# One core: row-table fill in the first block, weight products in the preparation, last routing reordered, inverse and recurrence in one block

### Which function is being tuned?

```python
x = x + L0_attn(ln(x))   # 4 sequences of 512 tokens, 128 wide
#   k = kr/|kr|; S = a*(S - b*(S k)k^T) + b*v k^T; o = (q^T S)*gate; out = o @ Wo + bo
x = x + L0_ffn(ln(x))    # 8 experts, the best one of each token, 128 -> 512 -> 128
x = x + L1_attn(ln(x), context)   # 8 heads of 128, 512 keys of width 96
#   kh = context @ Wk, vh = context @ Wv; softmax(scaled qh kh^T) vh @ Wout + bout
x = x + L1_ffn(ln(x))    # 8 experts, the best two of each token, gelu-gated
```

### What does the change do?

The nine fills move from SyncE's program of block 2 to the end of its program of block 1, behind waits for the loads of that block. The blocks of inverse and recurrence become one: each engine runs its inverse program and then its recurrence program, and TensorE waits on three new semaphores between them. The first eight units of `KeyValues` (all transposes and products) go through bank 7 and run between the steps of the preparation, two for each chunk. In block 4 the update of the running counts is split off (`count`) and comes later, the moments of chunk 2 move to the block before, those of chunk 3 forward, and the remaining 16 units are spread anew.

```diff
     def room(self, u):
-        return self.bank[1 + u % self.DEPTH]
+        return self.bank[7] if u < self.PRODUCTS else self.bank[1 + u % self.DEPTH]
     def tensor(self, pe, lo, hi):
...
-            if u >= self.DEPTH:
-                pe.wait_ge(self.s_out, u - self.DEPTH + 1)
+            if u:
+                pe.wait_ge(self.s_out, u if u <= self.PRODUCTS else max(u - self.DEPTH + 1, self.PRODUCTS))
...
         dve.tensor_copy(self.plan_i[:, lo:hi], self.pos[:, lo:hi]).then_inc(self.s_plan, 1)
+
+    def count(self, dve, r):
         dve.wait_ge(self.s_tot, r + 1)
-        dve.tensor_tensor(self.cum[:, :], self.cum[:, :], total, ALU.add).then_inc(self.s_cum, 1)
+        dve.tensor_tensor(self.cum[:, :], self.cum[:, :], self.total, ALU.add).then_inc(self.s_cum, 1)
         dve.wait_ge(self.s_cum, r + 1)
...  block 1, sync
                 keyvals.sync(sp)
+                sp.wait_ge(s_fillz, 2)
+                sp.wait_ge(s_x1, 16)
+                sp.wait_ge(s_wp, 64)
+                sp.wait_ge(keyvals.s_w, 16 * 5)
+                fill_rows(sp, fills[0])
...  block 2, sync
-                @block.sync
-                def _(sp):
-                    sp.wait_ge(s_fillz, 2)
-                    fill_rows(sp, fills[0])
...  preparation, tensor (scalar alike, with keyvals.scalar)
                               start=True, stop=True).then_inc(q_lt, 1)
+                    keyvals.tensor(pe, 2 * g, 2 * g + 1)
...
                     last.then_inc(q_at, 1)
+                    keyvals.tensor(pe, 2 * g + 1, 2 * g + 2)
                 for g in range(CHUNKS):
                     pe.wait_ge(d_r0, g + 1)
                     pe.wait_ge(a_lt, CHUNKS)
+                    if g == 0:
+                        pe.wait_ge(keyvals.s_out, keyvals.PRODUCTS)
...  recurrence, tensor
+                    inverse_tensor(pe)
+                    def inverted(g):
+                        pe.wait_ge(d_ri, g + 1)
+                        pe.wait_ge(a_ri, g + 1)
...
+                    inverted(0)
                     update(0)
+                    inverted(1)
                     zt(1)
+                    inverted(CHUNKS - 1)
+                    pe.wait_ge(p_ek, CHUNKS)
...  recurrence, vector
+                    rounds.moments(dve, 2)
                     g = CHUNKS - 1
                     dve.wait_ge(c_out, CHUNKS)
...  block 4, vector
                     rounds.choose(dve, 1)
-                    rounds.moments(dve, 2)
+                    rounds.moments(dve, 3)
                     rounds.gates(dve, 1)
                     rounds.place(dve, 1)
-                    rounds.moments(dve, 3)
                     rounds.seeds(dve, 2)
...
                     rounds.normalize_dve(dve, 3)
+                    rounds.count(dve, 1)
                     rounds.choose(dve, 2)
                     rounds.gates(dve, 2)
                     rounds.place(dve, 2)
+                    rounds.count(dve, 2)
...  block 4, tensor
-                    keyvals.tensor(pe, 0, 4)
+                    keyvals.tensor(pe, k, k + 3)          # k = 8
                     rounds.rank(pe, 1)
-                    keyvals.tensor(pe, 4, 10)
+                    keyvals.tensor(pe, k + 3, k + 7)
                     pe.wait_ge(rounds.s_row, 3)
                     rounds.turn(pe, 2)
-                    keyvals.tensor(pe, 10, 11)
...
-                    keyvals.tensor(pe, 11, 12)
                     rounds.router(pe, 2, 3)
-                    keyvals.tensor(pe, 12, 14)
+                    keyvals.tensor(pe, k + 7, k + 9)
                     rounds.rank(pe, 2)
-                    keyvals.tensor(pe, 14, keyvals.UNITS)
+                    keyvals.tensor(pe, k + 9, keyvals.UNITS)
...  block 4, scalar
-                    keyvals.scalar(act, 0, 9)
+                    keyvals.scalar(act, k, k + 6)
                     rounds.normalize_act(act, 2, 2)
```

More of the change, by code:

```diff
@@ L139, in place @@
         self.wout = sb("kv_wout", [P, HEADS, P])
-    def place_products(self, sb):
         self.wkT = sb("kv_wkT", [P, HEADS, CTX])
@@ L344, in place @@
         n = hi - lo
-        within, total = self.places(r)[1:]
+        within = self.places(r)[1]
         base, one = self.base[:, lo:hi, :], self.one[:, lo:hi, :]
@@ L680, in build @@
             a_r = sem("b_ar")
+            d_ri = sem("b_dri")
+            a_ri = sem("b_ari")
+            p_ek = sem("b_pek")
             KTb = s2("KTb", [P, 4, P])
             kbTb = s2("kbTb", [P, 4, P])
[L684 to L692, removed]
-                @block.sync
-                def _(sp):
-                    sp.wait_ge(s_fillz, 2)
-                    fill_rows(sp, fills[0])
-                @block.vector
-                def _(dve):
-                    for g in range(CHUNKS):
[L703 to L707, removed]
-                    for g in range(CHUNKS):
[L709 to L716, removed]
-                        if g:
[L719 to L740, removed]
@@ new lines, in grp, with col, kv, inverse_vector @@
+            def grp(t, g):
+                return t[:, 4 * g:4 * g + 4, :]
+            def col(t, g):
+                return last_col(t[:, 4 * g:4 * g + 4], P)
+            def kv(g, c):
+                return kvqg[:, 4 * g:4 * g + 4, c, :]
+            def inverse_vector(dve):
+                for g in range(CHUNKS):
+                    dve.tensor_tensor(kv(g, 0), kv(g, 0), col(rn, g), ALU.mult).then_inc(d_kn, 1)
+                    dve.wait_ge(d_kn, g + 1)
+                    dve.tensor_tensor(grp(kb, g), kv(g, 0), col(beta, g), ALU.mult).then_inc(d_kb, 1)
+                    dve.tensor_tensor(kv(g, 1), kv(g, 1), col(beta, g), ALU.mult).then_inc(d_kb, 1)
+                dve.tensor_tensor(bd[:, :], beta[:, :], dec[:, 0, :], ALU.mult).then_inc(d_kn, 1)
+                for g in range(CHUNKS):
+                    dve.wait_ge(q_tr, 5 * g + 3)
+                    dve.tensor_copy(grp(QT, g), quad(bank[2][:, :])).then_inc(d_ev, 1)
+                    dve.wait_ge(q_tr, 5 * g + 5)
+                    dve.tensor_copy(grp(gateT, g), quad(bank[4][:, :])).then_inc(d_ev, 1)
+                    dve.wait_ge(q_at, g + 1)
+                    dve.wait_ge(p_dt, g + 1)
+                    dve.tensor_tensor(grp(AT, g), quad(bank[6][:, :]), grp(DT, g), ALU.mult).then_inc(d_at, 1)
+                    dve.wait_ge(d_at, g + 1)
+                    if g:
+                        dve.wait_ge(d_r0, g)
+                    dve.tensor_tensor(t_a[:, :, :], grp(AT, g), mid_col(C[:, PAIRS, :], 4), ALU.mult).then_inc(d_c, 1)
+                    dve.wait_ge(d_c, g + 1)
+                    for h in HALVES:
+                        last = dve.tensor_tensor(grp(RB, g)[h, :, :], mid_col(C[h, IDENT, h], 4), t_a[h, :, h], ALU.subtract)
+                    last.then_inc(d_r0, 1)
+                chain.run(dve, dve.tensor_tensor(X[:, :, :], X[:, :, :], mid_col(bo_b[:, :], TILES), ALU.add))
+                for lv in range(1, last_lv):
+                    for g in range(CHUNKS):
+                        dve.wait_ge(q_y, lv * 4 + g + 1 - 4)
+                        dve.tensor_tensor(grp(TB, g), grp(TB, g), quad(bank[4 + g][:, 0:4 * H]), ALU.subtract).then_inc(d_t, 1)
+                    if lv <= CHUNKS:
+                        g = lv - 1
+                        dve.wait_ge(d_kn, CHUNKS + 1)
+                        dve.tensor_tensor(grp(bgK, g), kv(g, 0), col(bd, g), ALU.mult)
+                    else:
+                        keyvals.spread(dve)
+                dve.memset(RI[H:P, :, 0:H], 0.0)
+                dve.wait_ge(a_r, last_lv * 4)
+                for g in range(CHUNKS):
+                    dve.tensor_copy(grp(RI, g)[0:H, :, 0:H], grp(RB, g)[0:H, :, :])
+                for g in range(CHUNKS):
+                    dve.wait_ge(q_y, last_lv * 4 + g + 1 - 4)
+                    dve.tensor_scalar(grp(RI, g)[0:H, :, H:P], quad(bank[4 + g][0:H, 0:4 * H]), -1.0, None,
+                                      ALU.mult).then_inc(d_ri, 1)
@@ new lines, in inverse_gpsimd @@
+            def inverse_gpsimd(pool):
+                for g in range(CHUNKS):
+                    pool.tensor_tensor(grp(rla, g), mid_col(C[:, TRI_INC, :], 4), col(la, g), ALU.mult).then_inc(p_el, 1)
+                    pool.tensor_tensor(grp(gQ, g), kv(g, 2), last_col(dec[:, 0, 4 * g:4 * g + 4], P), ALU.mult).then_inc(p_el, 1)
+                    pool.wait_ge(a_lt, g + 1)
+                    pool.tensor_tensor(grp(DT, g), grp(DT, g), mid_col(C[:, TRI_INC, :], 4), ALU.mult).then_inc(p_dt, 1)
+                pool.wait_ge(q_lt, CHUNKS)
+                for lv in range(1, last_lv):
+                    for g in range(CHUNKS):
+                        pool.wait_ge(d_at, g + 1)
+                        pool.wait_ge(q_x, lv * 4 + (g + 1 - 4))
+                        pool.tensor_tensor(grp(AM, g), grp(AT, g),
+                                           mid_col(C[:, PAIRS + lv, :], 4),
+                                           ALU.mult).then_inc(p_am, 1)
```

(203 more changed lines are left out.)

### Where does the old version spend its time?

One profiled execution on the slowest core, in us unless ns is written; L12 is line 12 of the kernel. 1 busy time (PEld: TensorE's weight loads), 2 busy tenths in 40 slices (PEclk: granted clock), 3 DMA queues, 4 the chain that ended last, 5 costly groups with the idle time before them and its releaser, 6 DMA issues.

```text
span 695.0 us, 16715 instructions
## 1 busy us (share of the span) xinstructions
PE 608.0 (87%) x5008; PEld 511.6 (74%) x5008; DVE 424.1 (61%) x1575; ACT 337.8 (49%) x890; POOL 177.9 (26%) x256
## 2 busy tenths in 40 slices
PE   3967599989969919999999999999999989999990
PEld 2546599987469906777787777778777779989990
DVE  6489625564336627966767676766667756634443
ACT  1653245334424405565555555555555546555650
POOL 0045564103426510000202010110202033634441
PEclk9979889997989969999999999999999999999996
DMA  7169900015056569991000000000000455587735
GB/s 238 34 123 200 195 6 3 1 25 160 32 164 192 145 151 203 197 243 4 17 0 15 0 11 4 4 12 0 15 0 16 142 157 178 160 267 240 233 116 183
DMA packets 81761, 71.01 MB, mean 102 GB/s; under 512 B 18396, under 2 KB 63457, under 8 KB 81440
## 3 DMA queue, kind: packets, MB, share of 16 engines
q1 hardware_dynamic: 78176, 63.85, 38.4%
q0 software_dynamic: 3520, 6.35, 2.7%
HBM read 43.75 MB, written 27.34 MB: 102 GB/s over the span
## 4 chain that ended last, share of the span: by engine, by line
PE 50%; DVE 5%; issue 3%; DMA 3%; ACT 2%; POOL 1%; SPq 0%; ACTq 0%; DVEq 0%; POOLq 0%
PE bank L1813 16%; PE bank L1775 15%; PE bank L1833 7%; PE bank L1379 6%; PE bank L1411 3%; DMA e_back<-byrow 1%; POOL byrow L1536 1%; ACT e_hg L1446 1%; DVE X L2079 1%; DVE t_nmx L1933 1%; DMA t_back<-byrow 1%; DVE e_hT L1486 1%; DMA e_W<-in_w1b 0%; PE bank L1374 0%; DVE st L108 0%
## 5 line engine op out<-in xcount | busy, mean ns | idle before, releaser
L1813 PEld LDWEIGHTS bank<-wide,t_PT 128*128 128x128 f32 x1024 | 131.7, 192 | 53.8 <-issue 46.7
L1813 PE MATMUL bank<-wide,t_PT 128*128 128x128 f32 x1024 | 136.8, 277 | 2.7 <-DVE X L2079 2.4
L1907 ACT ACTIVATE t_PT<-bank 128x512 f32<-128x512 f32 x128 | 76.4, 597 | 125.9 <-PE bank L1833 125.9
L1775 PE MATMUL bank<-wide,t_xq 128*128 128x512 f32 x256 | 132.6, 601 | 0.8 <-POOL t_xq L1719 0.8
L1933 DVE TENSOR_REDUCE t_nmx<-bank 128x1 f32<-128x512 f32 x128 | 88.2, 689 | 51.4 <-PE bank L1775 47.3
L1876 ACT ACTIVATE t_Pr<-bank,t_nmx 128x512 f32<-128x512 f32 x128 | 87.2, 681 | 4.5 <-DVE t_nmx L1933 4.5
L1536 POOL DMA_INDIRECT byrow<-e_y,e_dst x62 | 60.5, 976 | 87.3 <-ACT e_y L1458 63.0
L1833 PE MATMUL bank<-C,t_Pr 128*128 128x128 f32 x512 | 77.0, 273 | 0.5 <-ACT t_Pr L1876 0.5
L1486 DVE SCALAR_TENSOR_TENSOR e_hT<-bank,c,e_hg 128x128 f32<-128x128 f32 x156 | 44.0, 345 | 53.1 <-PE bank L1411 34.6
L1734 POOL DMA_INDIRECT slots<-t_rows,plan_i x28 | 27.1, 968 | 169.4 <-DVE plan_i L2061 163.0
L1379 PE MATMUL bank<-e_xT,e_W 128*128 128x128 f32 x496 | 69.3, 279 | 1.1 <-DMA e_W<-in_w1a 1.1
(11 more groups left out here) (304 smaller groups left out, 936.7 us busy)
## 6 DMA issues: line engine op xcount, KB each, us to landing
slots<-fill SPq DMA_DIRECT2D x17, 1040.0 KB, 16.8
e_WG<-in_wgb SPq DMA_DIRECT2D x39, 256.0 KB
e_W<-in_w1b SPq DMA_DIRECT2D x39, 256.0 KB
e_W<-in_w1a SPq DMA_DIRECT2D x23, 256.0 KB
e_xs<-slots SPq DMA_DIRECT2D x62, 65.0 KB
w2a<-in_w2a SPq DMA_DIRECT2D x1, 2048.0 KB, 9.1
u<-in_w2b SPq DMA_DIRECT2D x1, 2048.0 KB, 11.6
e_back<-byrow SPq DMA_DIRECT2D x4, 512.0 KB
```

The costliest lines, as they stand in the source:

```text
L1775: pe.matmul(BS[u % 4][:, :], xq[u // HEADS][:, :], Kq[:, hd, :], start=True, stop=True).then_inc(s_s, 1)
L1813: last = pe.matmul(BO[:, 0:D], PT[u % 2][:, t * P:(t + 1) * P], VW[:, u % HEADS, t, :], start=(t == 0), stop=(t == KT_N - 1))
L1907: act.activation(PT[u % 2][:, :], BT[u % 2][:, :], ACT.Copy).then_inc(s_pt, 1)
```

### How long did it take before?

| | |
|---|---|
| time, median of 3 | 695.55 us |
| the profiled execution | 697.11 us, span 695.0 us, mean granted clock 0.943 |
| PE, DVE, ACT, POOL busy | 608.0 (87%), 424.1 (61%), 337.8 (49%), 177.9 us (26%) |
| chain that ended last, by engine | PE 50%, DVE 5%, issue 3%, DMA 3%, ACT 2%, POOL 1% |
| blocks 1, 2, 3, 4 begin at about | 0, 41.8, 117.8, 153.7 us |
| first load of block 5 issued at | 193.71 us |
| table fills | 17 DMAs in all, 1040.0 KB, 16.8 us to landing; nine of them in block 2 |
| last load of block 1 (`kv_wout`) | 11.1 us from issue to landing |

### What was predicted before the run?

It took chains across engines, so when each block can end, as the bound. 695.5 + 18 + 2.5 - 4 - 0.7 - 5.5 = 705.8 us; it predicted 705.5 us, 8 times in 10 between 698 and 711.

### Faster or slower?

The kernel now needs 1.5% more time.

The changed kernel took 705.28 us, median of four (703.47 to 709.16), against 695.84 us of the kernel before beside it. The ratio is 1.0152, 95% interval 1.0094 to 1.0210: 1.5% slower (by the two medians, 1.4%). The profiled execution has a span of 707.3 us at a mean granted clock of 0.934 (before: 695.0 us, 0.943).

The account below looks back on a forecast made before the run.

Parts of the forecast that it names:

- The meeting of all engines waits for the issues, plus 18 us: End of block 1: SyncE issues fills until about 59.5 us, so the inverse begins at about 59.8, not 41.8 us.
- The other side: Rival at block 1's end: the meeting does not wait for SyncE's issues; the time is about 688 us.
- The weight products between the preparation's steps, plus 2.5: Preparation: units around chunks 2 and 3 push the transpose VectorE takes at 71.69 us past its turn, plus 2.5 us.
- The inverse free of the fills, minus 4: Inverse: with the fills over, TensorE's 3.50 us stall and the next level's half clock go, minus 4 us.
- the join, minus 0.7: Between inverse and recurrence: making the two blocks one gives 0.7 us.
- Block 4, minus 5.5: Block 4: without the eight units the last rows, choice, plan and eight scatters come earlier, minus 5.5 us.

### Why was the prediction right?

**The main cause.** The kernel is slower because SyncE's nine DMA issues of the table fills were put at the end of the first block, where all engines meet. The issues held SyncE's queue for 38.5 us before and after (38.2 to 40.3 us wherever all nine stood together), and the block ended at 61.3 us instead of 41.8 with no engine running an instruction from 41 to 61 us. With only these issues put back behind the block's end the kernel took 690.31 us and was 0.4% faster than the one before beside it (693.60 us, ratio 0.9959). With only these moved in the kernel before, it was 2.3% slower (1.0232). With four of the nine left in the first block, so that SyncE was free before the others, the block ended at 40.9 us while the fills' traffic ran beside it (DMA share 1.15 from 22 to 41 us), and the kernel was 1.2% faster (0.9877).

**The meeting of all engines waits for the issues, plus 18 us: right.** The prediction read from one long row of SyncE's queue that issuing is held back, and from GpSimd's long wait that the block's end joins all engines. It measured plus 19.5: the issues began at 22.3 us and not at 21. The other side, that the meeting does not wait for SyncE, did not happen: all three waits that ended at 61.3 us ended together, and GpSimd's was put down to SyncE.

**The weight products between the preparation's steps, plus 2.5: too large.** VectorE did wait 1.67 us for the last transpose, as foreseen. But the preparation took 36.19 us against 36.08 before. Two pairs of kernels differ there in the products alone: with the fills beside the preparation it took 35.50 us with the products and 36.11 without, with the fills ahead of it 36.19 with them and 34.88 without. So they cost between -0.6 and 1.3 us. In the last 24 us of that stage VectorE was busy for 23.5 us before and for 19.5 after: two of its subtractions, of 2.56 and 2.78 us beside work of GpSimd, took 0.85 us each once they fell mostly or wholly outside it. The sum charged the wait in full and had no term for that gain.

**The inverse free of the fills, minus 4, and the join, minus 0.7: too small by nearly half.** With the fills over before the inverse, TensorE's stall and the half clock behind it were to go, and one block instead of two was to save a meeting (the join). The levels with the join gave back 8.3 us. In the three kernels whose fills ran into the levels TensorE stood 2.9 to 3.5 us with nothing to wait for (before, and both runs with all fills behind the meeting); in the three whose fills were over it did not. Between two kernels with the same TensorE programs the fills cost 36.05 against 31.52 us, 4.5 us, about the 4 of the prediction; between the kernel before and the one with the early fills alone, 39.86 against 33.88 us, 6.0 us. What was missing is the products' side: in the three kernels with products between the steps the first level ran at full clock, 2.08 us, and in the three without it at half clock, 3.26 to 3.60 us. With and without the products, 36.05 against 37.13 us, this is worth about 1.1 us where the fills run into the levels, and 1.6 us where they do not (31.52 against 33.88, less 0.76 for the join). So the 8.3 us are 6.0 for the fills, 0.8 for the join and 1.6 for the products, in that order. In the other order the fills' share is 4.5 us and 1.9 are left over (39.86 against 37.13, less the join): there the kernel before stood 0.6 us longer in its stall, and its work from the stall to the next group of matmuls took 6.23 us where it took 4.95, at half clock for longer.

**Block 4, minus 5.5: the step that failed.** The prediction said that the last choice, the last plan and the scatters all come earlier by that much. The choice did, by 4.9 us. Then TensorE's clock fell: from choice to plan it took 7.60 us instead of 4.53, as the ranking's 14 matmuls ran at 1.2 GHz (3.10 us) and not at 2.4 (1.68). Block 4 gained 1.5 us. In the three kernels with the eight units moved out of the block the ranking ran at half clock (3.10 us each time), in the three with the units in it at full clock (1.68 each time). Taking TensorE's work away before a chain that TensorE is part of slowed the chain. Why the clock fell there is not shown: around the last normalization TensorE was busy for 2.64 of 4 us at full clock in both kernels. The 1.5 us are also the worst of three: with the same block 4, the run with all fills behind the meeting gained 3.2 us and the one with the fills split 4.0. There the first three units of the block took 2.82 us, and in the changed kernel's trace 4.52 at half clock; none gained 5.5. With the products alone put back into block 4 it took 38.38 us instead of 36.80, so moving them was worth 1.6 us there, and the whole kernel was slower by 2.2 us by the medians (692.49 against 690.31) and by 0.16% by the ratios (0.9975 against 0.9959). The Trainium skill, "TensorE: Matmul & The Clock Gate", section "Part 1: The HAM clock gate", says that the throttled clock is the default and activity releases it. The two levels seen in the changed kernel agree with that, 0.50 in 20 idle us and 1.00 in the 31.5 us of the levels without a pause; that sentence alone does not tell why the ranking, with TensorE counted busy in 8.00 of 8 us, stood at 0.50.

**The total was right by luck: its errors cancel.** The terms were +18, +2.5, -4.7 and -5.5, together +10.3 us. Measured in the traces were +19.5, +0.1, -8.3 and -1.5, together +9.8 us (and +2.5 us in the recurrence and the rest, for which it had no term); by the medians the whole was 9.4. The gain of the inverse was 3.6 us too small and the cost of the preparation 2.4 too large, which made up for the gain of block 4, 4.0 too large, and the cost of the fills, 1.5 too small. The prediction had no reason for that balance.

### What carries over to other kernels?

A DMA that nothing waits for is still not free where it is issued: look at how long the issuing queue's row is, and at which meeting of the engines it can hold up. Move early only as many large issues as the queue can hand out before the other engines arrive; here four of nine, which with the rest of the change made the kernel 1.2% faster (0.9877) where all nine behind the meeting gave 0.4% (0.9959). And when work of TensorE is moved away from before a latency chain, compare the matmuls of that chain at both clock levels before the gain is counted.

### What did the runs show of the hardware?

- SyncE's queue handed out a 1040 KB fill of 520-byte rows only about every 5 us once a few were under way, wherever all nine stood together (38.2 to 40.3 us in five kernels), while the DMA share was 1.2 to 1.3. The meeting of the engines waits for the last issue, not for the landings: the DMA share was still 1.21 just behind it.
- With fills in flight TensorE stopped for 2.9 to 3.5 us in the levels of the inverse without a wait that the profile shows, in three kernels of three; without them never, in three of three. The place is one in TensorE's program and not in the work: counted in the profile's records from the start of the execution, it stood behind its 465th matmul in the kernel before and with the products back in block 4, and behind its 464th with the products in the preparation, where that is a different step of the levels. What it stops for is not shown. The Trainium skill, "Runtime: NRT & Kernel Launch", section "Instruction fetch mechanics", says that each engine's instructions come by a DMA queue of its own in blocks of 16 KiB, at a cost that is mostly hidden. The page of the profile agrees on the size for one of its two instruction queues (33 packets, 0.54 MB) and has half of it for the other (32 packets, 0.26 MB). That such a block came late behind the fills would fit the fixed place in the program, and no run here tested it.
- Units of the weight products between the preparation's steps kept TensorE's clock up for what came behind (first level 2.08 us with them, 3.26 to 3.60 without, three kernels each), and their absence from block 4 went with a fall of it (ranking 3.10 us without them, 1.68 with them, three kernels each).
- The clock of a short stretch is not fixed by the program: the same three units at the begin of block 4 took 4.52 us in one kernel's trace and 2.82 in two others with the same program, 1.7 us of one stage.
